# Expert stage, activation loads and the guard's steps rearranged in a cross-attention and expert kernel

## The chip, the cores and the metric

One core of one Trainium2 chip runs the whole program. The metric is the device time of one execution in microseconds (us). TensorE multiplies matrices, VectorE, ScalarE and GpSimd do the elementwise work, and SyncE here only starts transfers. The profile calls them PE (with PEld for its weight loads), DVE, ACT, POOL and SP; a q behind a name is the engine's own sequencer or DMA queue.

## The reference

32 batches of 100 rows by 128 go through cross-attention of 16 heads against a context of 1444 rows each, and then through a layer with 8 experts, of which each row uses one:

```python
x = x + _L0_xattn_ref(_layernorm(x), ctx_1024, wq, wk, wv, wo, bo)
x = x + _L0_ffn_ref(_layernorm(x), centroids, ln_g, ln_b, W1, b1, W2, b2)
...
assign = argmax(x @ centroids.T)            # one expert for each row
xn = (x - mean) * rsqrt(var + 1e-5) * ln_g[e] + ln_b[e]
y  = x + relu(xn @ W1[e] + b1[e]) @ W2[e] + b2[e]
```

The experts' hidden width is 512. The residual of the second line is added to y once more, so that each output row is the sum of an expert's product, its bias `b2` and a row that was computed before the experts.

## The kernel before

**Attention.** The 32 batches run through a software pipeline. Each batch has 16 units: TensorE computes scores (L1125), ScalarE takes their exponentials (L552), TensorE weighs the values with them (L1164). Between the units TensorE does small jobs for neighbouring batches, in the order of the list `JOBS`: keys of the next batch in three parts (K0, K1, K2, L1062), its values (V0 to V2, L1081), the norm and query of the batch after that (T, Q), and output, routing and placing of the batch before (OT at L1095, OX, O, R0, R1, R2). All jobs share one PSUM bank, `AUX_BANK`. A job may start only when VectorE has emptied the bank of the job before (`aux_free`), and VectorE takes the jobs in the same written order: an instruction of VectorE that waits holds up every job behind it.

Keys and queries are written to SBUF in three bfloat16 parts and are laid out for the scores by transfers within SBUF. SyncE starts them: six for the queries (L444) and six for the keys (L439), once for each half of a batch. SyncE's queue is in written order too. Its `batch` waits until half the units of a batch are scored, starts the next batch's query operand, the last third of its context (L432) and its first key operand, then two thirds of the context after that, and, when all 16 units are scored, the second halves of both operands.

The activations x lie in `x_s`. Batches 0 to 2 are loaded at the very start, and the other 29 in one transfer that stands among the `ROW_LOADS` (L427), ahead of the first `batch` of SyncE. VectorE waits for it once, between batch 0 and batch 1.

**Last rows.** Rows of a batch are put by expert into `y_dram` with an indirect transfer of GpSimd (L352). Free rows behind the experts' ranges are filled by eight transfers (L499). After batch 31 the chain of its rows stands alone: sum and inverse of the softmax are judged by a guard (`judge_sums`, L803 to L806), whose verdict goes through TensorE (job B0, L1240) to a flag (`raise_flag`, L812, L814), by which each engine decides whether a safer second pass is wanted. It isn't with these inputs. Then VectorE writes the table of the 32 tiles (L916 to L936): their first row in `y_dram` and their expert.

**Experts.** 32 tiles of 128 rows, in 8 sets of buffers (`TB`) with 4 for the output (`OB`). SyncE loads the tile's rows (L527) and weights W1 (L530), each after reading the table into a register (L526, L529). From the ninth tile on ScalarE issues the weights of the odd tiles (L598). TensorE transposes tile k+2 (L1302), VectorE applies gain and shift (L1020), TensorE computes the hidden layer of tile k+1 (L1312), ScalarE its relu (L591), and TensorE the result of tile k (L1326). VectorE adds `b2` to it (L1031, `finish`), GpSimd adds the residual (L409) and stores the tile by an indirect transfer (L412), both in `tile_out`. The output's landing (`out_stored`) frees the buffers for VectorE (four tiles later) and for SyncE's loads (eight tiles later).

## Time and profile before

| | us |
|---|---|
| median of 3 runs (941.37 to 944.04) | 942.67 |
| the profiled execution, its own time | 942.64 |
| its span in the trace | 940.8 |
| TensorE busy | 851.2 (90%) |
| ScalarE busy | 609.5 (65%) |
| VectorE busy | 512.9 (55%) |
| GpSimd busy | 293.1 (31%) |

A row of the page gives busy time in us and the mean of one instruction in ns; a row of the timeline gives start, length, engine, line, operation and operands, how many instructions it merges, and in brackets the idle time of the engine before it with what ended it. Matmuls are pipelined, so that lengths of neighbouring groups overlap: distances between starts are safer to read. The attention takes the span up to about 831 us, the last rows go to about 846 us, the experts to 934 us, and the rest is the last transfer and the end of the program.

### The profile page before, as it was taken

How to read it: one execution, taken by the hardware profiler on the slowest of the kernel's cores; microseconds unless marked ns; L12 is line 12 of the kernel's file. 1: busy time of each engine (PE TensorE's matmuls, PEld its weight loads, DVE VectorE, ACT ScalarE, POOL GpSimd, SP SyncE). 2: the span in 40 equal slices, each digit the busy share in tenths (PEclk: the TensorE clock that was granted, in tenths of full speed). 3: DMA queues.
4: the chain of work that ended last, by engine and by line, in shares of the span. 5: the costliest groups of instructions: out<-in, count | busy, mean ns of one | idle time of the engine just before them, and what ended most of it. 6: DMA issues, size and time to landing. Idle time of an engine off the chain costs nothing.

```text
span 940.8 us, 38834 instructions
## 1 busy us (share of the span) xinstructions
PE 851.2 (90%) x14337; PEld 562.1 (60%) x14338; DVE 512.9 (55%) x1666; ACT 609.5 (65%) x643; POOL 293.1 (31%) x524
## 2 busy tenths in 40 slices
PE   5799999999999999999999999999999999937993
PEld 3456656566656556656565666666666666627893
DVE  6355665655556556656556556565565665452231
ACT  2467777777676776767676767767677677723451
POOL 3123323232232333232222332223333222222664
PEclk8899999999999999999999999999999999977997
DMA  7655555656555555555555565555555555666661
GB/s 180 151 133 132 124 125 141 141 140 143 133 126 125 139 140 131 134 126 128 122 136 141 140 142 136 130 124 134 140 134 136 128 129 123 180 178 201 197 189 29
DMA packets 145327, 130.78 MB, mean 139 GB/s; under 512 B 66754, under 2 KB 131341, under 8 KB 145164
## 3 DMA queue, kind: packets, MB, share of 16 engines
q1 hardware_dynamic: 139000, 121.58, 53.6%
q0 software_dynamic: 3136, 5.08, 2.0%
q10 hardware_dynamic: 3156, 3.69, 1.3%
q8 instruction: 19, 0.31, 0.1%
q14 instruction: 16, 0.13, 0.0%
HBM read 41.24 MB, written 8.68 MB: 53 GB/s over the span
## 4 chain that ended last, share of the span: by engine, by line
PE 62%; DVE 14%; issue 10%; POOL 5%; SPq 5%; DMA 2%; DVEq 1%; POOLq 0%; ACT 0%; ACTq 0%
PE ps L1164 20%; PE ps L1125 12%; PE ps L1081 11%; PE ps L1062 10%; DVE arena L674 3%; DVE arena L683 3%; POOL out_x L412 3%; POOL arena L409 2%; SPq L444 1%; PE ps L1088 1%; PE ps L1073 1%; SPq L427 1%; DVE arena L704 1%; PE ps L1068 1%; PE ps L1106 1%
## 5 line engine op out<-in xcount | busy, mean ns | idle before, releaser
L552 ACT ACTIVATE arena<-ps 128x1200 f32<-128x1200 f32 x512 | 571.4, 1169 | 252.1 <-PE ps L1125 251.9
L1164 PE MATMUL ps<-arena 128*17 128x200 f32 x6144 | 311.7, 336 | 0.0
L1164 PEld LDWEIGHTS ps<-arena 128*17 128x17 f32 x6144 | 154.5, 97 | 127.0 <-issue 60.7
L1125 PE MATMUL ps<-arena 64*128 64x100 bf16 x6144 | 195.4, 206 | 5.1 <-DMA arena<-arena 3.1
L1125 PEld LDWEIGHTS ps<-arena 64*128 64x128 bf16 x6144 | 156.0, 94 | 54.6 <-issue 25.6
L308 POOL TENSOR_TENSOR arena<-arena 128x512 bf16<-128x512 f32 (+1 forms) x96 | 106.2, 1106 | 223.0 <-DVE arena L690 223.0
L1062 PE MATMUL ps<-arena,wk_s 128*128 128x512 f32 (+1 forms) x192 | 106.2, 637 | 16.7 <-DMA arena<-in_ctxT 9.0
L704 DVE COPY arena<-ps 128x512 f32<-128x512 f32 (+1 forms) x96 | 62.0, 646 | 101.1 <-PE ps L1081 101.1
L1081 PE MATMUL ps<-wv_s,arena 128*128 128x128 f32 (+1 forms) x768 | 116.2, 291 | 0.0
L674 DVE CAST arena<-ps 128x512 bf16<-128x512 f32 (+1 forms) x96 | 63.2, 659 | 94.1 <-PE ps L1062 94.1
L352 POOL DMA_INDIRECT y_dram<-row,slot_i x32 | 33.9, 1061 | 228.9 <-DVE slot_i L794 211.4
L1081 PEld LDWEIGHTS ps<-wv_s,arena 128*128 128x128 f32 (+1 forms) x768 | 91.9, 187 | 19.6 <-issue 10.6
L591 ACT ACTIVATE arena<-ps,arena 128x128 f32<-128x128 f32 x128 | 36.6, 368 | 59.3 <-PE ps L1312 59.3
L683 DVE TENSOR_TENSOR arena<-ps,arena 128x512 f32<-128x512 f32 (+1 forms) x96 | 63.2, 659 | 8.5
L1062 PEld LDWEIGHTS ps<-arena,wk_s 128*128 128x128 f32 x192 | 29.2, 192 | 35.1 <-DVE run L795 11.5
L690 DVE CAST arena<-arena 128x512 bf16<-128x512 f32 (+1 forms) x96 | 39.4, 411 | 3.2
L412 POOL DMA_INDIRECT out_x<-arena x32 | 31.7, 992 | 28.1 <-POOL arena L409 26.1
L1312 PE MATMUL ps<-arena 128*128 128x128 f32 x256 | 36.6, 289 | 4.3 <-DVE arena L1020 4.2
L1326 PE MATMUL ps<-w_s,arena 128*128 x256 | 35.7, 284 | 2.0 <-ACT arena L591 1.9
L1312 PEld LDWEIGHTS ps<-arena 128*128 128x128 f32 x256 | 33.0, 201 | 6.0 <-DVE arena L1020 5.7
L1326 PEld LDWEIGHTS ps<-w_s,arena 128*128 128x128 f32 x256 | 32.0, 196 | 4.1 <-issue 3.8
L1020 DVE TENSOR_SCALAR arena<-ps,arena 128x128 f32<-128x128 f32 x32 | 13.1, 409 | 33.2 <-PE ps L1302 18.2
(111 smaller groups left out, 612.8 us busy)
## 6 DMA issues: line engine op xcount, KB each, us to landing
arena<-arena SPq DMA_DIRECT2D x192, 192.0 KB, 3.9
arena<-arena SPq DMA_DIRECT2D x192, 169.0 KB, 3.4
arena<-in_ctxT SPq DMA_DIRECT2D x64, 256.0 KB, 3.6
arena<-arena SPq DMA_DIRECT2D x380, 25.0 KB, 1.9
arena<-in_ctxT SPq DMA_DIRECT2D x32, 210.0 KB, 2.6
arena<-in_pack SPq DMA_DIRECT2D x20, 259.0 KB, 2.8
arena<-y_dram SPq DMA_DIRECT2D x32, 128.5 KB, 2.6
arena<-in_pack ACTq DMA_DIRECT2D x12, 259.0 KB, 3.4
```

The costliest lines, as they stand in the source:

```text
L308: nc.gpsimd.tensor_tensor(kparts[par][:, 2, m0:m0 + mn], krest[j][:, 0:mn], kparts[par][:, 1, m0:m0 + mn], ALU.subtract).then_inc(k_split, 1)
L412: nc.gpsimd.indirect_dma_start(out.rearrange("b n d -> (b n) d"), bass.IndirectOffsetOnAxis(ap=y_t[j][:, 2 * D:2 * D + 1].bitcast(I32), ax ...
L552: nc.scalar.activation(probs[u % PSLOTS], ps[:, r:r + UB, 0:4 * N], ACT.Exp, scale=SCALE)\
L674: nc.vector.tensor_copy(kparts[par][:, 0, m0:m0 + mn], ps[:, bank, 0:mn]).then_inc(k_steps, 1)
L683: nc.vector.tensor_tensor(krest[j][:, 0:mn], ps[:, bank, 0:mn], kparts[par][:, 0, m0:m0 + mn], ALU.subtract)\
L704: ins = nc.vector.tensor_copy(va[:, t0:t0 + whole, :, 0:VW - 1], ps[:, bank, 0:whole * D].rearrange("m (t p d) -> m t p d", t=whole, p=HP) ...
L1062: nc.tensor.matmul(ps[:, bank, 0:mn], wk_s[:, :], ctx_s[:, m0:m0 + mn], start=True, stop=True)\
L1081: last = nc.tensor.matmul(ps[0:mn, bank, k * D:(k + 1) * D], ctx_s[:, t * P:t * P + mn], wv_s[:, :], start=True, stop=True)
L1125: return nc.tensor.matmul(ps[:, bank, c * N:(c + 1) * N], ks[t // HT][rows, j, t % HT * P:(t % HT + 1) * P], qs[t // HT][rows, j, :], star ...
L1164: last = nc.tensor.matmul(ps[q:q + VW, O_BANK, c:c + 2 * N], va[:, t, p, :], probs[u % PSLOTS][:, k, i * 2 * N:(i + 1) * 2 * N], start=(t ...
L1312: ins = nc.tensor.matmul(ps[:, HIDDEN[j % 2] + c // 2, (c % 2) * P:(c % 2 + 1) * P], w[:, c * P:(c + 1) * P], f_x[j % 2], start=True, stop ...
L1326: last = nc.tensor.matmul(o, f_h[j % 2][:, c, :], w[:, c * D:(c + 1) * D], start=(c == 0), stop=(c == FC - 1))
```

## The change

**Experts.** VectorE now adds residual and `b2` into `f_o` before the result is there, waits for itself, and then adds the result from PSUM. GpSimd only issues the indirect store, and its 32 tiles are written out instead of looped. SyncE loads all weights. It has no second read of the table: the expert is `row // REGION`, with `REGION` enlarged from 3584 to 4096 rows and a ninth, empty set of weights for the row that means "no tile". ScalarE issues no transfer there.

**Activations.** The start loads four batches (0 to 3) instead of three. The other 28 come in four pieces of seven batches, all started by SyncE within its first `batch`: two behind the first key operand, one behind the two thirds of context, one at its end, behind the second key operand. VectorE waits for all four between batch 0 and batch 1, where it waited for the one transfer.

**Guard.** The second step of `judge_sums` no longer waits for itself at once: `row_variance` stands between it and the third. `raise_flag` comes after `row_norm`, and its transpose on TensorE writes PSUM bank 0 with a semaphore of its own, outside the jobs' order.

```diff
@@ tile_out (GpSimd)
-                nc.gpsimd.tensor_tensor(f_o[j % OB], f_o[j % OB], y_t[j][:, D:2 * D], ALU.add).then_inc(f_o_done, 1)
-                met()
-                pool.wait_ge(f_o_done, k + 1)
...
-            with pool.Fori(0, TILES // TB) as i:
-                for j in range(TB):
-                    tile_out(i * TB + j, j)
+            for k in range(TILES):
+                tile_out(k, k % TB)
@@ finish (VectorE)
-                dve.wait_ge(f_y_ps, k + 3)
-
                 if stores is not None:
                     dve.wait_ge(out_stored[j % OB], stores * 16)
-                nc.vector.tensor_tensor(f_o[j % OB], ps[:, 4 + j % 2, 0:D], b2_s[:, bass.ds(expert, 1), :].squeeze(1),
-                                        ALU.add).then_inc(f_half, 1)
+                nc.vector.tensor_tensor(f_o[j % OB], y_t[j][:, D:2 * D], b2_s[:, bass.ds(expert, 1), :].squeeze(1),
+                                        ALU.add).then_inc(f_o_done, 1)
+                dve.wait_ge(f_o_done, k + 1)
+                dve.wait_ge(f_y_ps, k + 3)
+                nc.vector.tensor_tensor(f_o[j % OB], f_o[j % OB], ps[:, 4 + j % 2, 0:D], ALU.add).then_inc(f_half, 1)
@@ tile (SyncE)
-                if reused is None or j % 2 == 0:
-                    expert = sp.value_load(table[0:1, 0, bass.ds(k, 1)], min_val=0, max_val=E - 1)
-                    sp.dma_start(w_t[j], pack[bass.ds(expert, 1)].squeeze(0)).then_inc(w_loaded[j], 16)
+                sp.dma_start(w_t[j], pack[bass.ds(row // REGION, 1)].squeeze(0)).then_inc(w_loaded[j], 16)
@@ batch (SyncE)
                 key_operand(b + 1, other, 0)
+                if kind == "first":
+                    load(X_LOADS, X_LOADS + 2)
...
                     context(b + 2, 1)
+                if kind == "first":
+                    load(X_LOADS + 2, X_LOADS + 3)
...
                 key_operand(b + 1, other, 1)
+                if kind == "first":
+                    load(X_LOADS + 3, X_LOADS + 4)
@@ VectorE, between batch 0 and 1
-            for name in ("x1", "rank", "run"):
+            for name in ("x1", "x2", "x3", "x4", "rank", "run"):
                 dve.wait_ge(loaded[name], 16)
@@ VectorE, after batch 31
             judge_sums()
-            row_variance()
+            row_norm(B - 1, rlink)
             raise_flag()
-            row_norm(B - 1, rlink)
```

The order of instructions shows three places. SyncE in the first batch, before; L427 are the loads, L444 and L439 the query and key operands, L432 the context:

```order
L427 DMA run<-in_first_row 100x8
L427 DMA x_s<-in_x 100x29x128
L427 DMA ids_s<-in_ids 100x32
L427 DMA pad_s<-in_pad_row 128x257
L444 DMA arena<-arena 16x8x100 [waits sc_ps1,sc_ps0,q_split]
L444 DMA arena<-arena 16x8x100 x5
L432 DMA arena<-in_ctxT 128x420 [waits aux_ps]
```

and in the changed kernel (loads L428, context L433, operands L445 and L440):

```order
L428 DMA pad_s<-in_pad_row 128x257
L445 DMA arena<-arena 16x8x100 [waits sc_ps1,sc_ps0,q_split]
L445 DMA arena<-arena 16x8x100 x5
L433 DMA arena<-in_ctxT 128x420 [waits aux_ps]
L440 DMA arena<-arena 16x8x768 [waits k_split]
L440 DMA arena<-arena 16x8x768 x5
L428 DMA x_s<-in_x 100x7x128 x2
L433 DMA arena<-in_ctxT 128x512 [waits aux_ps] x2
L428 DMA x_s<-in_x 100x7x128
L445 DMA arena<-arena 16x8x100 [waits sc_ps1,sc_ps0]
L445 DMA arena<-arena 16x8x100 x5
L440 DMA arena<-arena 16x8x676 [waits k_split]
L440 DMA arena<-arena 16x8x676 x5
L428 DMA x_s<-in_x 100x7x128
```

The large load has left the place ahead of the first operands, and its last piece now stands behind everything that the first batch issues.

SyncE in the loop over the expert tiles, two tiles before (L527 rows, L530 weights):

```order
L526 ISA [waits out_stored0]
L526 TENSOR_LOAD table
L526 ISA x2
L527 ISA
L527 DMA arena<-y_dram 128x257
L529 ISA
L529 TENSOR_LOAD table
L529 ISA x2
L530 ISA
L530 DMA arena<-in_pack 128x518
L526 ISA [waits out_stored1]
L526 TENSOR_LOAD table
```

and one tile in the changed kernel (L534 rows, L535 weights):

```order
L533 ISA [waits out_stored1]
L533 TENSOR_LOAD table
L533 ISA x2
L534 ISA
L534 DMA arena<-y_dram 128x257
L535 ISA
L535 DMA arena<-in_pack 128x518
```

Of a tile's steps the second read of the table is gone, and the weights are now in every tile.

VectorE in the expert loop, one tile before (L1020 gain and shift, L1031 the addition of `b2`):

```order
L1020 TENSOR_SCALAR arena<-ps,arena 128x128 [waits w_loaded2,f_T_ps]
L1025 TENSOR_LOAD table
L1025 ISA x2
L1031 ISA [waits out_stored0,f_y_ps]
L1031 TENSOR_TENSOR arena<-ps,b_s 128x128
```

and in the changed kernel:

```order
L1015 TENSOR_SCALAR arena<-ps,arena 128x128 [waits w_loaded2,f_T_ps]
L1020 TENSOR_LOAD table
L1020 ISA x2
L1024 ISA [waits out_stored0]
L1024 TENSOR_TENSOR arena<-arena,b_s 128x128
L1028 TENSOR_TENSOR arena<-arena,ps 128x128 [waits f_y_ps,f_o_done]
```

The wait for the result moved from the first addition to a second one, which is new.

## Rows read from the trace of the kernel before

**Rows 1.** Windows: span, busy us by engine, clock, DMA share, GB/s.

```profile
44.00:46.00 2.00, 2.00 (x40) 1.36 (x40) 1.53 (x3) 1.26 (x2) 0.32 (x1) 0.51 1.07 224
60.00:85.30 25.30, 24.07 (x436) 15.30 (x439) 15.13 (x49) 17.86 (x18) 7.60 (x14) 1.00 0.57 135
860.00:920.00 60.00, 55.30 (x463) 52.27 (x462) 18.92 (x54) 30.85 (x109) 37.21 (x52) 1.00 0.69 202
```

**Rows 2.** Timeline of the experts, GpSimd: one period, and the last store.

```profile
886.16 0.99 POOL L412 DMA_INDIRECT out_x<-arena  x1 [0.85 <-POOL arena L409]
887.18 0.46 POOL L409 TENSOR_TENSOR arena<-arena 128x128 f32<-128x128 f32 x1
888.50 0.99 POOL L412 DMA_INDIRECT out_x<-arena  x1 [0.86 <-POOL arena L409]
...
932.73 0.99 POOL L412 DMA_INDIRECT out_x<-arena  x1 [0.85 <-DMA out_x<-arena]
```

**Rows 3.** Timeline of the experts, TensorE: hidden layers six and seven, last results.

```profile
863.88 1.06 PE L1312 MATMUL ps<-arena 128*128 128x128 f32 x8
...
865.78 1.06 PE L1312 MATMUL ps<-arena 128*128 128x128 f32 x8
...
922.27 1.06 PE L1312 MATMUL ps<-arena 128*128 128x128 f32 x8
923.16 1.95 PE L1326 MATMUL ps<-w_s,arena 128*128 x16
```

**Rows 4.** Timeline of the first batch, all engines.

```profile
27.21 6.52 SPq L427 DMA_DIRECT2D ids_s<-in_ids  x1
...
39.36 0.59 SPq L432 DMA_DIRECT2D arena<-in_ctxT  x1
...
42.33 1.60 PE L1062 MATMUL ps<-arena,wk_s 128*128 128x420 f32 x2 [4.58 <-DMA arena<-in_ctxT]
...
46.57 1.16 PE L1081 MATMUL ps<-wv_s,arena 128*128 128x128 f32 x8
...
48.51 3.75 SPq L444 DMA_DIRECT2D arena<-arena  x6
...
52.30 4.30 SPq L439 DMA_DIRECT2D arena<-arena  x6
...
54.52 0.69 DVE L674 CAST arena<-ps 128x512 bf16<-128x512 f32 x1 [1.30 <-PE ps L1062]
...
56.10 0.64 PE L1095 MATMUL ps<-ident_s,arena 128*100 128x128 f32 x4
```

**Rows 5.** The same jobs K2 and V1 one batch later.

```profile
68.33 0.97 PE L1062 MATMUL ps<-arena,wk_s 128*128 128x420 f32 x2
...
71.04 1.16 PE L1081 MATMUL ps<-wv_s,arena 128*128 128x128 f32 x8
```

**Rows 6.** Timeline of the last rows, VectorE.

```profile
836.32 0.17 DVE L753 BATCH_NORM_AGGREGATE r_mv<-r_stats 100x2 f32<-100x6 f32 x1
...
838.44 0.26 DVE L775 COPY yT<-ps 128x100 f32<-128x100 f32 x1 [0.32 <-PE ps L1106]
```

**Rows 7.** Timeline of SyncE's queue, first expert tiles.

```profile
847.10 0.36 SPq L527 DMA_DIRECT2D arena<-y_dram  x1
848.22 0.34 SPq L530 DMA_DIRECT2D arena<-in_pack  x1
849.32 0.33 SPq L527 DMA_DIRECT2D arena<-y_dram  x1
```

**Rows 8.** Timeline: a store by GpSimd beside two additions of VectorE.

```profile
843.11 1.06 POOL L352 DMA_INDIRECT y_dram<-row,slot_i  x1 [3.29 <-DVE slot_i L794]
843.29 0.41 DVE L924 TENSOR_TENSOR t_ge<-tile_row_s,t_cum 1x256 f32<-1x256 f32 x1
...
844.62 0.41 DVE L929 TENSOR_TENSOR t_ge<-t_ge,t_skip 1x256 f32<-1x256 f32 x1
```

**Rows 9.** Issues of transfers: operands, queue, count, KB each, median us to landing.

```profile
arena<-arena SPq DMA_DIRECT2D x192, 169.0 KB, 3.4
...
arena<-in_pack SPq DMA_DIRECT2D x20, 259.0 KB, 2.8
```

**Rows 10.** Waits of the expert stage: us in total, times, longest.

```profile
DVE arena L1020 <- DMA arena<-in_pack: 14.9, 9, 5.1
```

More of the change, by code:

```diff
@@ L70 @@
 ACT_TERMS = 4
+XB = (4, 11, 18, 25, 32)
 PSLOTS = 4
@@ L90 @@
     "last": [n for n in JOBS if n[0] in "OR" or n == "V2"],
-    "after": ["OT", "OX", "O", "B0", "R0", "R1", "R2"],
+    "after": ["OT", "OX", "O", "R0", "R1", "R2"],
     "again": ["T", "Q", "O", "R0", "R1", "R2"],
@@ L228, in build @@
         consts = [("wk", wk_s[:, :], wkT),
-                  ("x0", x_s[:, 0:3, :], x[0:3].rearrange("b n d -> n b d")), ("ident", ident_s[:, :], ident),
+                  ("x0", x_s[:, 0:XB[0], :], x[0:XB[0]].rearrange("b n d -> n b d")), ("ident", ident_s[:, :], ident),
                   ("wq", wq_s[:, :], wqT), ("wv", wv_s[:, :], wvT), ("bo", bo_s[:, :], bo),
@@ L232, in build @@
                   ("rank", rank_s[:, :], rank), ("run", run[:, :], first_row),
-                  ("x1", x_s[:, 3:B, :], x[3:B].rearrange("b n d -> n b d")),
                   ("ids", ids_s[:, :], ids), ("pad", pad_s[:, :], pad_row),
@@ L236, in build @@
                   ("prefix", prefix_s[:, :, :], prefix), ("tile_row", tile_row_s[:, :], tile_row),
+                  *((f"x{k + 1}", x_s[:, b0:b1, :], x[b0:b1].rearrange("b n d -> n b d"))
+                    for k, (b0, b1) in enumerate(zip(XB, XB[1:]))),
                   ("w2", w2_s[:, :, :], w2), ("b2", b2_s[:, :, :], b2)]
         QUERY_LOADS = (1, 6)
-        ROW_LOADS = (6, 14)
-        LATE_LOADS = (14, 18)
-        EXPERT_LOADS = (18, 20)
+        ROW_LOADS = (6, 13)
+        LATE_LOADS = (13, 17)
+        X_LOADS = 17
+        EXPERT_LOADS = (X_LOADS + len(XB) - 1, X_LOADS + len(XB) + 1)
         loaded = {name: sem for (name, _, _), sem in zip(consts, sems(" ".join(f"load_{c[0]}" for c in consts)))}
@@ L592, in hidden @@
                                          ps[:, HIDDEN[j % 2] + c // 2, (c % 2) * P:(c % 2 + 1) * P], ACT.Relu, bias=w_t[j][:, 2 + c:3 + c]).then_inc(f_hid, 1)
-            def weights(k, j, n):
-                act.wait_ge(f_hid, n)
-                expert = act.value_load(table[0:1, 0, bass.ds(k + TB, 1)], min_val=0, max_val=E - 1)
-                act.dma_start(w_t[j], pack[bass.ds(expert, 1)].squeeze(0)).then_inc(w_loaded[j], 16)
-            with act.Fori(0, TILES // TB - 1) as i:
+            with act.Fori(0, TILES // TB) as i:
                 for j in range(TB):
                     hidden(i * TB + j, j, i)
-                    if j % 2 == 0 and j:
-                        weights(i * TB + (j - 1), j - 1, (i * TB + j) * FC)
-                weights(i * TB + (TB - 1), TB - 1, (i * TB + TB) * FC)
-            for j in range(TB):
-                hidden(TILES - TB + j, j, TILES // TB - 1)
         @block.vector
@@ L803, in judge_sums @@
                 link(nc.vector.tensor_scalar(s_all[:, :], s_all[:, :], SUM_MAX, None, ALU.is_le))
-                link(nc.vector.tensor_scalar(s_inv_all[:, :], s_inv_all[:, :], INVERSE_MAX, None, ALU.is_le))
-                link(nc.vector.tensor_tensor(s_all[:, :], s_all[:, :], s_inv_all[:, :], ALU.mult))
+                nc.vector.tensor_scalar(s_inv_all[:, :], s_inv_all[:, :], INVERSE_MAX, None, ALU.is_le).then_inc(s_steps, 1)
+                row_variance()
+                dve.wait_ge(s_steps, 2)
+                nc.vector.tensor_tensor(s_all[:, :], s_all[:, :], s_inv_all[:, :], ALU.mult).then_inc(s_steps, 1)
+                dve.wait_ge(s_steps, 3)
                 nc.vector.tensor_reduce(ok_col[:, :], s_all[:, :], AX.X, ALU.min).then_inc(b_col, 1)
             def raise_flag():
-                n = job(B, "B0", "after")
-                dve.wait_ge(aux_ps, n + 1)
-                nc.vector.tensor_reduce(bok[:, :], ps[0:1, AUX_BANK, 0:N], AX.X, ALU.min).then_inc(aux_free, 1)
-                dve.wait_ge(aux_free, n + 1)
+                dve.wait_ge(ok_ps, 1)
+                nc.vector.tensor_reduce(bok[:, :], ps[0:1, 0, 0:N], AX.X, ALU.min).then_inc(b_ok, 1)
+                dve.wait_ge(b_ok, 1)
                 nc.vector.tensor_scalar(flag[:, :], bok[:, :], -1.0, 1.0, ALU.mult, ALU.add).then_inc(flag_ready, 1)
@@ L1237, in _ @@
             output(job(B, "O", "after"))
-            pe.wait_ge(aux_free, job(B, "B0", "after"))
             pe.wait_ge(b_col, 1)
-            nc.tensor.transpose(ps[0:1, AUX_BANK, 0:N], ok_col[:, :], ident_s[0:N, 0:N]).then_inc(aux_ps, 1)
+            nc.tensor.transpose(ps[0:1, 0, 0:N], ok_col[:, :], ident_s[0:N, 0:N]).then_inc(ok_ps, 1)
             rowsT(B - 1, job(B, "R0", "after"))
```

16 lines of the change are left out of this document (9 added, 7 removed).

## Prediction

> **What bounds the kernel now.** I read the windows first, to see which engine fills each stage, then the timeline of that stage on the engines that are near their limit. In the main loop TensorE is busy 24.07 of 25.30 us, at the full clock of 2.4 GHz (granted 1.00); nothing of the change touches that loop from batch 1 on, so its some 29 periods stay [rows 1]. In the expert stage TensorE is still busy 55.30 of 60 us, but that is an average over pipelined lengths. GpSimd shows the real pace: it goes from one store to the next in 888.50 − 886.16 = 2.34 us without a pause that another engine ends: 0.99 for the store, 0.46 for its addition, 0.86 of preparing the next store [rows 2]. TensorE at its own pace needs 865.78 − 863.88 = 1.90 us for a tile [rows 3]. So the experts are bound by GpSimd, whose last store begins at 932.73, while TensorE's last results begin at 923.16 [rows 2, 3]. In the first batch TensorE stands still for 4.58 us before job K2, because the context for it is issued only at 39.36: SyncE was held for 6.52 us by the small load behind the load of x in the queue (29 × 100 rows of 512 bytes, 1450 KB) [rows 4].
>
> **The experts.** GpSimd loses its addition (0.46 us). What is left is 0.99 + 0.86 = 1.85 us for a tile if the preparation can't overlap the store before, less if it can; either is below TensorE's 1.90 [rows 2, 3]. TensorE becomes the bound. VectorE gets one addition more, at some 0.3 us (the copy of 100 columns at 838.44 took 0.26 [rows 6]); it lies between gain-and-shift and the end of the result, where VectorE idles (18.92 us busy in 60 [rows 1]), so I take it at nothing. If that cover is gone it costs its own 0.3 us a tile.
> SyncE: rows to weights takes 848.22 − 847.10 = 1.12 us, weights to rows 1.10 [rows 7]. Of the 1.12 the transfer is 0.36; without the table read I put the rest at 0.25, the cost of a few register steps, so 0.6 us (bounds 0.36 and 1.12). A tile then takes 1.1 + 0.6 = 1.7 us, under 1.90. ScalarE's share of the weights was not on its path, its removal is worth nothing. What SyncE loses in help it gets back in the read it drops, but with 1.7 of 1.90 us its slack is small.
>
> The stage's start: the first weights are issued 1.12 − 0.6 = 0.5 us sooner after the first rows.
>
> The stage's end: TensorE's seventh hidden layer is at 865.78 now and the 32nd at 922.27 [rows 3]. With the start 0.8 us sooner (0.5, and 0.3 from the guard, below) the seventh is at 865.0. 25 tiles at 1.90 would bring the 32nd to 912.5. Some tiles will still wait for their weights: that wait is 14.9 us in 9 places now, 5.1 of it at the start [rows 10], and a weight load takes 2.8 us to land [rows 9], behind an output that has to land first. I add 0.05 us a tile, 1.3 us in all (bounds 0, and 0.2 a tile, 5 us, if half of the (14.9 − 5.1) us keeps its place), so the 32nd at 913.8. From the hidden layer to both results is 923.16 + 1.95 − 922.27 = 2.84 us; VectorE's addition with its wait about 0.5; then 0.86 to 1.0 of preparation. The last store begins at 913.8 + 2.84 + 0.5 + 0.95 = 918.1 instead of 932.73: **−14.6 us** (bounds −16 and −11), the guard's part in it. What comes after the last store stays.
>
> **Contention on SBUF.** The new addition reads both operands from SBUF while GpSimd prepares stores. An addition with two operands in SBUF that ran inside a store, at 843.29, took 0.41 us, and its like outside one, at 844.62, took 0.41 us too [rows 8]. I charge nothing. The Trainium skill, SBUF — State Buffer, section "SBUF: two separate sides", says that VectorE and GpSimd share one pair of ports as a lock, and that a VectorE operation with two SBUF inputs takes it against a GpSimd operation that reads SBUF; the later one waits for the whole of the other. By that rule the addition could lose up to the store's length in tiles where the two meet. The trace speaks against it, but with operands of one partition only. The case is a rival below.
>
> **The activations.** What goes: SyncE reaches the query operand when half of batch 0 is scored, not after the load. The context for K2 is issued some 6 us sooner (39.36 less 6.52, plus a bit of waiting for the scores) and lands before TensorE asks. The stall of 4.58 us goes. Behind it TensorE ran at half clock: granted 0.51 from 44 to 46 us, 1.2 GHz [rows 1]. K2 to V1 took 46.57 − 42.33 = 4.24 us against 71.04 − 68.33 = 2.71 us at full clock [rows 4, 5], so 1.5 us more go. Everything from K2 on is **6.1 us** sooner.
> What comes: the last piece of x is issued behind the second key operand. On the old clock of the trace these twelve transfers run from 48.51 to 52.30 + 4.30 = 56.60, and they are tied to the scores of batch 0, so they keep that place relative to TensorE [rows 4]. The piece is 350 KB. A key transfer of 169 KB lands 3.4 us after its issue [rows 9]; the big load moved 1450 KB in about 6.9 us, 210 KB each us, so 350 KB take 1.7 us, and behind the last key transfer the piece lands about 4.2 us after its issue, at 56.7 + 4.2 = 60.9. VectorE waits for it ahead of K0 of batch 1, which it took at 54.52. It then needs two operations of 0.69 before it frees the bank, and TensorE's next job, OT, which began at 56.10, waits [rows 4]: 60.9 + 1.5 = 62.4, a new stall of **6.3 us**, with everything behind VectorE's queue in it. It will be followed by half clock as well, 1.3 us by the same pair. And each piece may hold SyncE as the big one did, in proportion to its size: 6.9 × 350 / 1450 = 1.7 us, of which for the third piece, ahead of the query operand, up to 1.2 us delay the chain; I take 0.6, about half.
> Sum: −6.1 + 6.3 + 1.3 + 0.6 = **+2.1 us**. Bounds: if the piece lands 3.0 us after its issue, no SyncE time and no half clock, −6.1 + 5.1 = −1.0; if it lands after 5.5 us, with the full 1.2 and 1.5, +4.2. The fourth batch in the first load adds a third to it, 50 KB beside other loads: nothing.
>
> **The guard.** L753 now comes two steps of 0.2 us sooner, at 835.92 instead of 836.32, and the norm behind it too. But the flag's two steps, which lay in GpSimd's time, now stand ahead of the copy at 838.44 [rows 6], about 0.1 us. Net −0.3 us, bounds −0.4 and +0.2. It is in the start of the experts above.
>
> **Sum.** −14.6 + 2.1 = −12.5. The profiled execution took 942.64 us (span 940.8), and the median is 942.67, so I predict **930.1 us**.
>
> **Rivals.**
> A. *The new bound of the experts is later than TensorE.* Waits for weights or SyncE's 1.7 us grow, and a tile takes 2.05 to 2.2 us. 25 × (2.15 − 1.95) = 5 us more: about 935 (932.5 to 937). For it: 1.7 to 1.90 is near, transfers already are at 0.69 of their share and the same bytes must go in less time [rows 1]. Against: SyncE issues the first eight sets faster.
> B. *The front gains.* The last piece lands early and the clock holds: 3.1 us less than forecast, 927.0; with the stall gone entirely 942.64 − 14.6 − 6.1 = 921.9, for which the piece would have to land before it is issued, and I give that nothing.
> C. *The addition waits for the store, in every tile.* The cycle would be 0.99 store, 0.3 addition, 0.1 wait, 0.3 addition, 0.95 preparation: 2.64 us a tile. 25 × (2.64 − 1.95) = 17 us, so 947, **slower**. It decides from (12.5 / 25) + 1.95 = 2.45 us a tile. Against it: rows 8, and that the addition can slip ahead of the store in every other tile; then only about 1 us is lost, which lies in my range. This is the rule of the Trainium skill's page SBUF — State Buffer, above, at its worst.
> D. *GpSimd stays the bound.* If back-to-back stores need more than 1.85 us, say 2.2, the change gives back the addition only: 32 × (2.34 − 2.2) = 4.5, with 2.1 lost in front 940, **no change**. Against it: the 0.86 us of preparation is measured behind an addition it had to wait for, so it's an upper bound if anything.
>
> **How the numbers follow.** Forecast 0.62 (927.5 to 933), A 0.17, B 0.13, C 0.04, D 0.04. The range goes down to both good bounds together, 942.64 − 16 − 1.0 = 925.6, and up to where most of A is in: 925.5 to 936.5. A measurement of this kernel tells 0.3%, 2.8 us, from no change. Faster by more (forecast, A, B): 0.92. Within (D): 0.04. Slower (C): 0.04.
>
> **What would show it.** Right: no wait of TensorE before K2 in batch 0; a wait of VectorE for `x_s` of 5 to 7 us ahead of K0 of batch 1 and a stall of OT about as long, both near 50 to 56 us; steady tiles at 1.90 us between hidden layers; last store near 932.73 − 14.6 + 2.1 = 920; GpSimd idle between stores, ended by VectorE. Wrong: OT on time in batch 1 (then the front gained 6), stores of GpSimd back to back at over 1.9 us, tiles over 2 us apart, or a first addition longer than 0.3 us.

## The result and the profile after

| | before | after |
|---|---|---|
| median (6 runs each, us) | 943.22 (940.39 to 944.28) | 938.39 (935.17 to 939.98) |
| ratio | | 0.9947, 95% interval 0.9922 to 0.9972 |
| profiled execution: own time, span | 942.64, 940.8 | 938.41, 936.5 |
| last store of GpSimd begins | 932.73 [rows 2] | 928.44 |

The change gains 4.2 us in the profiled executions and 4.8 in the medians. I had forecast 12.5 and a range of 925.5 to 936.5. The side was right, the size was not, and 938.39 lies above the range. In the trace the last store was to begin at 932.73 − 14.6 + 2.1 = 920.2 (the prediction rounds it to 920). It begins at 928.44, so 8.2 us have to be found.

**The first batch.** SyncE's queue in the changed kernel. Columns: start, length, queue, line, operation, operands, number merged. L428 are the loads, L433 the contexts, L445 and L440 the query and key operands.

```profile
38.87 1.47 SPq L428 DMA_DIRECT2D x_s<-in_x  x2
40.38 4.07 SPq L433 DMA_DIRECT2D arena<-in_ctxT  x2
44.50 0.37 SPq L428 DMA_DIRECT2D x_s<-in_x  x1
44.97 5.42 SPq L445 DMA_DIRECT2D arena<-arena  x6
50.43 3.83 SPq L440 DMA_DIRECT2D arena<-arena  x6
54.30 0.53 SPq L428 DMA_DIRECT2D x_s<-in_x  x1
```

All engines in the same stretch, with what each waited for:

```profile
37.82 0.97 PE L1058 MATMUL ps<-arena,wk_s 128*128 128x420 f32 x2
...
40.53 1.16 PE L1077 MATMUL ps<-wv_s,arena 128*128 128x128 f32 x8
...
48.52 1.12 PE L1058 MATMUL ps<-arena,wk_s 128*128 128x512 f32 x2 [1.30 <-DMA arena<-in_ctxT]
...
59.72 0.69 DVE L668 CAST arena<-ps 128x512 bf16<-128x512 f32 x1 [12.53 <-DMA x_s<-in_x]
...
61.30 1.09 PE L1091 MATMUL ps<-ident_s,arena 128*100 128x128 f32 x4 [9.86 <-DVE arena L677]
```

K2 (37.82) no longer waits, where it waited 4.58 us [rows 4], and V1 follows it by 40.53 − 37.82 = 2.71 us, exactly the full-clock distance of [rows 5]. That half of the front went as forecast. But VectorE then waits 12.53 us for the last piece of `x_s`, and TensorE 9.86 us behind it. Behind that stall TensorE runs at half clock. Windows of the changed kernel: span, busy us by engine, granted clock, DMA share, GB/s.

```profile
54.00:56.00 2.00, 0.00 (x0) 0.00 (x0) 0.00 (x0) 0.00 (x0) 0.00 (x0) 0.99 1.08 209
56.00:58.00 2.00, 0.00 (x0) 0.00 (x0) 0.00 (x0) 0.00 (x0) 0.00 (x0) 0.50 0.82 171
...
64.00:66.00 2.00, 2.00 (x34) 1.22 (x26) 0.81 (x3) 0.22 (x1) 0.76 (x3) 0.50 0.03 8
66.00:68.00 2.00, 2.00 (x26) 0.93 (x26) 0.69 (x1) 2.00 (x2) 0.00 (x0) 0.95 0.07 13
```

From 56 to 66 us it is granted 0.50, that is 1.2 GHz, and full clock comes back soon after 66. K2 of the next batch is the point from which everything is steady:

```profile
75.50 0.97 PE L1058 MATMUL ps<-arena,wk_s 128*128 128x420 f32 x2
```

It was at 68.33 [rows 5], so the front (everything up to this K2) costs **7.2 us** where I forecast 2.1.

**The experts.** GpSimd in the steady stage, and at its end:

```profile
886.24 0.97 POOL L414 DMA_INDIRECT out_x<-arena  x1 [1.19 <-DVE arena L1028]
887.76 0.97 POOL L414 DMA_INDIRECT out_x<-arena  x1 [0.55 <-issue]
889.64 0.97 POOL L414 DMA_INDIRECT out_x<-arena  x1 [0.91 <-DVE arena L1028]
...
927.17 0.97 POOL L414 DMA_INDIRECT out_x<-arena  x1 [0.82 <-DVE arena L1028]
928.44 0.97 POOL L414 DMA_INDIRECT out_x<-arena  x1 [0.31 <-issue]
```

The stores now wait for VectorE's second addition (L1028). When nothing is waited for, the next store begins 928.44 − 927.17 = 1.27 us after the last one, with 0.31 between them: of the 0.85 of preparation seen before [rows 2] 0.31 is left where GpSimd has no addition of its own. Why it is less isn't shown. TensorE's hidden layers:

```profile
859.46 2.07 PE L1307 MATMUL ps<-arena 128*128 128x128 f32 x8 [1.53 <-DVE arena L1015]
...
869.03 1.06 PE L1307 MATMUL ps<-arena 128*128 128x128 f32 x8
...
874.72 1.06 PE L1307 MATMUL ps<-arena 128*128 128x128 f32 x8
...
924.03 1.06 PE L1307 MATMUL ps<-arena 128*128 128x128 f32 x8
```

These are layers 1, 4, 7 and 32. From the seventh to the last there are 25 tiles in 49.31 us, 1.97 us each (forecast: 1.95; before, 2.26 by [rows 3]). VectorE's two additions, grouped by line (count, busy us, mean ns, idle before):

```profile
L1024 DVE TENSOR_TENSOR arena<-arena,b_s 128x128 f32<-128x128 f32 x32 | 9.3, 292 | 14.1 <-issue 14.1
L1028 DVE TENSOR_TENSOR arena<-arena,ps 128x128 f32<-128x128 f32 x32 | 9.2, 287 | 2.6 <-PE ps L1321 1.5
```

L1024 reads both operands from SBUF and takes 292 ns on the mean, 293 at most. 24 of the 32 run wholly inside one of GpSimd's stores, as this one does inside the store of 887.76, and take no longer:

```profile
888.24 0.29 DVE L1024 TENSOR_TENSOR arena<-arena,b_s 128x128 f32<-128x128 f32 x1 [0.43 <-issue]
```

**Between attention and experts.** GpSimd's stores of the rows of batches 29 and 30 in the kernel before:

```profile
811.43 1.06 POOL L352 DMA_INDIRECT y_dram<-row,slot_i  x1 [6.79 <-DVE slot_i L794]
834.01 1.06 POOL L352 DMA_INDIRECT y_dram<-row,slot_i  x1 [10.24 <-DMA y_dram<-pad_s]
```

and of batches 29, 30 and 31 in the changed one, with SyncE's first expert transfers behind them:

```profile
818.58 1.06 POOL L357 DMA_INDIRECT y_dram<-row,slot_i  x1 [6.78 <-DVE slot_i L788]
842.13 1.06 POOL L357 DMA_INDIRECT y_dram<-row,slot_i  x1 [11.22 <-DMA y_dram<-pad_s]
...
850.86 1.06 POOL L357 DMA_INDIRECT y_dram<-row,slot_i  x1 [3.30 <-DVE slot_i L788]
```

```profile
854.86 0.35 SPq L534 DMA_DIRECT2D arena<-y_dram  x1
855.46 1.00 SPq L535 DMA_DIRECT2D arena<-in_pack  x1
857.24 0.33 SPq L534 DMA_DIRECT2D arena<-y_dram  x1
```

The store of batch 31's rows comes 8.73 us behind that of batch 30; before it was 843.11 − 834.01 = 9.10 ([rows 8] has 843.11), so the guard gained 0.37 us where 0.3 was forecast. Rows to weights is 0.60 us, as forecast. But batch 30's store waits for the pads, the filling rows that SyncE writes (L506; L499 before), and it comes 842.13 − 834.01 = 8.1 us later than before, 1.0 more than the front's shift.

### The profile page after: what moved, and what is told of

It is laid out like the page before. It is cut to its first block, busy times and chain, and to the rows that moved or that the text cites. A ratio compares the mean times of both kernels' runs of the same rounds, so it can differ in the third digit from the quotient of the medians.

```text
span 936.5 us, 38661 instructions
## 1 busy us (share of the span) xinstructions
PE 849.6 (91%) x14337; PEld 563.0 (60%) x14338; DVE 521.9 (56%) x1698; ACT 609.7 (65%) x642; POOL 278.3 (30%) x492
## 4 chain that ended last, share of the span: by engine, by line
PE 71%; DVE 14%; issue 7%; SPq 3%; DMA 3%; DVEq 1%; POOL 0%; ACTq 0%; ACT 0%; POOLq 0%
PE ps L1160 21%; PE ps L1121 13%; PE ps L1077 11%; PE ps L1058 10%; DVE arena L668 3%; DVE arena L677 3%; PE ps L1307 3%; PE ps L1321 3%; PE ps L1084 1%; PE ps L1069 1%; PE ps L1091 1%; DVE arena L698 1%; DMA y_dram<-pad_s 1%; PE ps L1064 1%; PE ps L1102 1%
## 5 line engine op out<-in xcount | busy, mean ns | idle before, releaser
L1091 PE MATMUL ps<-ident_s,arena 128*100 128x128 f32 x128 | 21.0, 288 | 10.8 <-DVE arena L677 9.9
## 6 DMA issues: line engine op xcount, KB each, us to landing
y_dram<-pad_s SPq DMA_DIRECT2D x8, 385.5 KB, 5.1
```

## The experiments

Four numbers of each trace are needed throughout. *Front* is the start of batch 1's K2. *Pads* is the distance from GpSimd's store of batch 29's rows to that of batch 30's, which waits for the pads' landing in every trace. *Guard* is the distance from there to batch 31's store. *Experts* is the distance from the first load of rows to the last store.

| kernel | median us | ratio to before (95%) | front | pads | guard | experts |
|---|---|---|---|---|---|---|
| before | 943.22 | 1 | 68.33 | 22.58 | 9.10 | 85.63 |
| before, again (g3) | 943.59, one run | | 69.13 | 22.55 | 9.12 | 85.61 |
| after | 938.39 | 0.9947 (0.9922 to 0.9972) | 75.50 | 23.55 | 8.73 | 73.58 |
| after, again (g4) | 936.29, one run | | 75.43 | 24.19 | 8.73 | 71.33 |
| e1 experts only | 933.95 | 0.9893 (0.987 to 0.9915) | 69.52 | 26.12 | 9.11 | 71.60 |
| e2 loads of x only | 951.26 | 1.0068 (1.0042 to 1.0094) | 75.89 | 25.60 | 9.11 | 85.65 |
| e4 guard only | 944.51, one run | | 67.98 | 24.07 | 8.73 | 86.12 |
| e3 wait behind batch 1 | 930.37 | 0.9845 (0.9813 to 0.9877) | 65.11 | 26.48 | 8.86 | 72.68 |
| f1 last piece earlier | 930.84 | 0.9877 (0.986 to 0.9893) | 69.38 | 24.44 | 8.74 | 72.50 |
| f2 e3, pieces behind contexts | 929.67 | 0.9868 (0.9849 to 0.9887) | 68.52 | 25.18 | 8.73 | 71.15 |
| f3 pads before weights | 934.49 | 0.9919 (0.9899 to 0.994) | 75.07 | 20.81 | 9.46 | 71.96 |
| f4 x one batch each, and f3 | 920.82 | 0.9786 (0.976 to 0.9812) | 61.62 | 21.58 | 8.74 | 72.74 |
| g2 x one batch each | 923.52 | 0.98 (0.9776 to 0.9823) | 62.61 | 23.80 | 8.86 | 72.35 |
| g1 f4 with a warm TensorE | 922.95 | 0.9789 (0.9765 to 0.9812) | 62.16 | 21.05 | 8.97 | 75.37 |

The medians of before, in the four sets of runs, lie between 941.96 and 944.98, so the ratios compare better than the medians.

### The three parts apart: e1, e2, e4

e1 has the change's expert stage alone:

```diff
-                nc.gpsimd.tensor_tensor(f_o[j % OB], f_o[j % OB], y_t[j][:, D:2 * D], ALU.add).then_inc(f_o_done, 1)
...
+                nc.vector.tensor_tensor(f_o[j % OB], y_t[j][:, D:2 * D], b2_s[:, bass.ds(expert, 1), :].squeeze(1),
+                                        ALU.add).then_inc(f_o_done, 1)
...
-                    expert = sp.value_load(table[0:1, 0, bass.ds(k, 1)], min_val=0, max_val=E - 1)
...
+                sp.dma_start(w_t[j], pack[bass.ds(row // REGION, 1)].squeeze(0)).then_inc(w_loaded[j], 16)
```

> The kernel before with the expert part alone (GpSimd's addition moved to VectorE, all weights by SyncE with the expert worked out from the row, REGION 4096). If the expert stage gave 12 us and the loss sits in the front of the changed kernel, this kernel takes 943.2 - 12 = 931 us, TensorE's expert tiles are 1.9 to 2.0 us apart, and its first batch reads like the kernel before (K2 waits about 4.6 us for the context). Rival, that the expert part brings less than 12 us by itself because something later in the program gives it back: 936 or more.

Measured: 0.9893. The stage itself is 85.63 − 71.60 = 14.0 us shorter. The whole gains 11.0 in the medians, so the time lies between the 931 of the theory and the 936 of the rival, and 9.2 in the profiled execution, where the pads took 3.5 us longer than in that of before and the front 1.2 (14.0 − 3.5 − 1.2 = 9.3).

e2 has the loads of `x` alone, with the wait for all four pieces ahead of batch 1:

```diff
+                if kind == "first":
+                    load(X_LOADS, X_LOADS + 2)
...
+                if kind == "first":
+                    load(X_LOADS + 2, X_LOADS + 3)
...
+                if kind == "first":
+                    load(X_LOADS + 3, X_LOADS + 4)
...
-            for name in ("x1", "rank", "run"):
+            for name in ("x1", "x2", "x3", "x4", "rank", "run"):
```

> The kernel before with the four late pieces of x alone. If the front is what lost time in the changed kernel, this one is slower by 7 us: 950, with VectorE waiting for x_s until about 59 us and TensorE's job OT of batch 1 standing still for 9 to 10 us. By the prediction's own sum it would be 2 us slower, 945.

Measured: 1.0068, 6.3 us slower, with the front at 75.89, VectorE waiting for `x_s` until 59.91 and OT standing still for 9.73 us. This part of the change is a loss by itself.

e4 has the guard alone (`row_variance` between the steps of `judge_sums`, `raise_flag` behind `row_norm`, the transpose to bank 0):

```diff
-                link(nc.vector.tensor_scalar(s_inv_all[:, :], s_inv_all[:, :], INVERSE_MAX, None, ALU.is_le))
...
+                nc.vector.tensor_scalar(s_inv_all[:, :], s_inv_all[:, :], INVERSE_MAX, None, ALU.is_le).then_inc(s_steps, 1)
+                row_variance()
...
-            row_variance()
+            row_norm(B - 1, rlink)
             raise_flag()
-            row_norm(B - 1, rlink)
```

> The kernel before with the guard's reordering alone. From GpSimd's late store of batch 30's rows to SyncE's first load of expert rows it takes 847.10 - 834.01 = 13.09 us before; in the changed kernel 12.73. If that 0.36 us is the guard's, it shows here too; by the prediction 0.3. A single time can't show it, the distance in the trace can.

Measured: one run, 944.51, which can't tell 0.3 us. The trace can: 8.73 us of guard, against 9.10 to 9.12 in the four traces with the old order (before twice, e1, e2). The guard is worth 0.37 us in such a trace; 1.5 us of pads hide it in this run. With the new order the stretch is mostly 8.73 to 8.97, and 9.46 in f3.

### The wait itself: e3

The changed kernel, where VectorE waits for the four pieces behind batch 1 (its turn prepares the rows of batch 3, which are in the first load; those of batch 4 are first read in the turn of batch 2). The four loads count on one semaphore.

```diff
+        for name in ("x2", "x3", "x4"):
+            loaded[name] = loaded["x1"]
...
-            for name in ("x1", "x2", "x3", "x4", "rank", "run"):
+            for name in ("rank", "run"):
...
+                dve.wait_ge(loaded["x1"], 64)
```

> The changed kernel, with one edit: VectorE waits for the four pieces behind batch 1 (whose activations are in the first load) instead of ahead of it; all transfers stay where they are. If the wait for the last piece is the whole loss, the stall of 9.9 us ahead of OT goes and with it the 1.8 us of half clock after it: 938.4 - 11.7 = 927. Rival, that the pieces hold SyncE and with it the operands of batch 1, so that TensorE stalls at the scores of the second half instead: 932 to 936, with a wait for the key operand in batch 1.

Measured: 0.9845. The front falls from 75.50 to 65.11, 10.4 us; the clock stays at 1.00 from 44 to 64 us, and OT (52.52) waits for nothing. The time lies between the theory's 927 and the rival's 932: pads took 26.48 us here, 3.9 more than before, and the wait shown below is left. SyncE issues the same things in the same order; only who waits for them changed. So the loss sat in that wait, with the half clock behind it. One loss is left:

```profile
40.18 4.39 SPq L435 DMA_DIRECT2D arena<-in_ctxT  x2
...
49.60 1.12 PE L1061 MATMUL ps<-arena,wk_s 128*128 128x512 f32 x2 [2.37 <-DMA arena<-in_ctxT]
```

The contexts stand behind the first two pieces in SyncE's queue, and TensorE waits 2.37 us for one of them.

### How late the last piece is: f1

The changed kernel, with its wait left in place and the last piece issued beside the third:

```diff
-                    load(X_LOADS + 2, X_LOADS + 3)
+                    load(X_LOADS + 2, X_LOADS + 4)
...
-                if kind == "first":
-                    load(X_LOADS + 3, X_LOADS + 4)
```

> The changed kernel, with one line moved: SyncE issues the fourth piece of x (seven batches) together with the third, ahead of batch 0's query operand, instead of behind the key operand. VectorE's wait for all pieces stays ahead of batch 1. Theory (what the changed kernel loses in front is VectorE waiting at 59.72 us for the piece that SyncE issued last, at 54.30): the piece is issued near 46, lands near 51, VectorE's first addition of batch 1 (L668) waits 2 to 4 us instead of 12.5 and TensorE's L1091 waits 2 to 4 instead of 9.9; with the half clock gone that is worth 6 to 8 us: 931 to 932. Rival (the SyncE queue is what is late; it is held by the rows of x wherever they stand, and the query and key operands of batch 0 are then issued some 2 us later and batch 1's after them): TensorE waits for operands instead, and the time stays at 936 to 939.

Measured: 0.9877, front 69.38, 6.1 us earlier. In time the theory's case, though VectorE waits 6.06 us where it had 2 to 4 (TensorE's 3.96 is at its edge), and the hold that the rival names is there too:

```profile
44.35 1.51 SPq L428 DMA_DIRECT2D x_s<-in_x  x2
45.97 7.14 SPq L445 DMA_DIRECT2D arena<-arena  x6
53.15 3.83 SPq L440 DMA_DIRECT2D arena<-arena  x6
```

```profile
53.44 0.69 DVE L666 CAST arena<-ps 128x512 bf16<-128x512 f32 x1 [6.06 <-DMA x_s<-in_x]
...
55.01 1.09 PE L1089 MATMUL ps<-ident_s,arena 128*100 128x128 f32 x4 [3.96 <-DVE arena L675]
```

The query operand behind one piece took 5.42 us to issue, behind two it takes 7.14, and behind none it took 3.75 [rows 4]: each piece of 350 KB holds SyncE's queue for **1.7 us**, the figure that I had worked out from the big load. It is not the same in every trace: in e3, with the same order of issues, the six behind one piece took 4.34 us, and the key operand's six behind them 4.56 instead of after's 3.83. The pieces, issued by 45.86, are there for VectorE only at 53.44, 7.6 us later, beside the operands' traffic; and the half clock is not gone: the granted clock from 52 to 60 us is 0.59 on the mean.

### Moving the hold: f2

e3, with the first two pieces moved behind the context thirds:

```diff
-                if kind == "first":
-                    load(X_LOADS, X_LOADS + 2)
...
-                    load(X_LOADS + 2, X_LOADS + 3)
+                    load(X_LOADS, X_LOADS + 3)
```

> The kernel of e3 (VectorE waits for the four pieces only behind batch 1), with the first two pieces of x moved from ahead of batch 0's context thirds to behind them, so that three pieces are issued in a row there. Theory (in e3 the second context third is issued 2.3 us after its operand was ready, because the two pieces ahead of it hold SyncE's queue, and TensorE's first context matmul of batch 1's K0 waits 2.37 us for it): that wait goes, and the time is 2 to 2.5 us below e3, 928. Rival (the hold only moves: the query operand of batch 0 is then issued 5 us late, and the score matmuls that need it wait as much or more): 930 to 933, with K0's wait gone and a new wait ahead of the scores.

Measured: 0.9868, no better than e3's 0.9845, and the front is 3.4 us later (68.52). The rival was right:

```profile
42.89 4.63 SPq L430 DMA_DIRECT2D x_s<-in_x  x3
47.62 5.71 SPq L447 DMA_DIRECT2D arena<-arena  x6
...
60.87 0.78 PE L1122 MATMUL ps<-arena 64*128 64x100 bf16 x24 [4.04 <-DMA arena<-arena]
```

K0 no longer waits, and the scores wait 4.04 us for operands instead. Three pieces of rows hold the queue for some 5 us wherever they stand in this batch.

### Taking the hold away: f4 and g2

The start loads three batches, and then each batch's turn loads one batch of `x`, ahead of its context thirds. VectorE waits for each batch's own rows.

```diff
-                if kind == "first":
-                    load(X_LOADS, X_LOADS + 2)
+                if more:
+                    sp.dma_start(x_s[:, bass.ds(b + XB, 1), :], x[bass.ds(b + XB, 1)].rearrange("b n d -> n b d"))\
+                        .then_inc(x_more, 16)
...
+                    if kind == "middle":
+                        dve.wait_ge(x_more, b * 16)
```

f4 has this and f3's edit below; g2 has it alone.

> The changed kernel with x loaded otherwise: three batches at the start (before: 32; changed: four), then one batch (b + 3) in each batch's turn, ahead of its context thirds, with VectorE waiting for each batch's own rows; the wait of f3 is in it too. Theory (SyncE's queue is held in proportion to the rows of x issued at once; 48 KB hold it for a few tenths of a us, and no piece is waited for): batch 0 starts 4.5 us earlier as in the changed kernel, nothing is given back at batch 1, so the steady batches run 5 to 6 us earlier than in the kernel before, and with the experts' 12 to 13 us the time is 924 to 927. Rival (each batch of the steady loop is bound by SyncE's issues, and one more of 48 KB a batch makes each of the 30 batches some 0.1 to 0.3 us longer): 3 to 9 us come back, 928 to 935, with the period of the batches longer than before's 26.3 us or so in the trace.

> The kernel of f4 without SyncE's wait for the pads' stores ahead of the second weights' loads; what is left against the changed kernel is the loading of x by one batch each. It parts f4's gain. Theory (the loading of x is worth the front's 13 to 14 us against the changed kernel, the pads' wait 2 to 4): from GpSimd's store of batch 29's rows to batch 30's it takes 23.5 to 26.5 us as in the other kernels without that wait, instead of 21.6, and the time is 923 to 925. Rival (in f4 the pads' wait did nothing, and the shorter distance is chance): 920 to 921.5 with a distance near 21.6.

Measured: f4 0.9786, the fastest of all kernels here (920.82 against 941.96 for before beside it), and g2 0.98. A piece of 50 KB costs the queue about half a microsecond (L454), and the context behind it is on time:

```profile
38.09 0.53 SPq L454 DMA_DIRECT2D x_s<-in_x  x1
38.67 2.73 SPq L430 DMA_DIRECT2D arena<-in_ctxT  x2
41.82 3.82 SPq L442 DMA_DIRECT2D arena<-arena  x6
```

The front is at 61.62, 6.7 us before the old kernel's and 13.9 before the changed one's. My −6.1 for the front without a new stall was nearly right. The rival, SyncE as the bound of the steady loop, fell: K2 of batches 2 and 30 are 793.70 − 86.81 = 706.89 us apart, and 800.82 − 93.54 = 707.28 in the kernel before, some 25.25 us a batch in both (the expectation's "26.3" is a slip of mine). f4's own theory asked for 924 to 927, and it came out 3 us lower. By the four distances its trace is 6.7 (front) + 1.0 (pads) + 0.4 (guard) + 12.9 (experts) = 21.0 us shorter than that of before; the theory had 5 to 6 for the front and nothing for pads and guard. g2 measures 923.52, as expected, with pads at 23.80. The intervals of f4 and g2 overlap (0.9786 and 0.98), so what the pads' wait adds here is seen in the traces (2.2 us of pads) and not in the times.

### The pads: f3, and the profiles taken again

The changed kernel, where SyncE starts the second weights (`w2` and `b2`, 2.5 MB) only behind the pads' landing:

```diff
             store_pads(1)
+            sp.wait_ge(pads_stored, E * 16)
             load(*EXPERT_LOADS)
```

> The changed kernel with one wait more: SyncE starts the loads of the experts' second weights (w2, b2) only when the pads' indirect stores have landed, so that they no longer run beside them. Theory (GpSimd's last row stores stand behind the pads, whose landing takes 18.4 to 21.7 us from issue in the traces so far, depending on what shares the DMA engines): the pads land sooner, GpSimd's store of batch 30's rows no longer waits for them, its distance from the pads' issue falls by 1 to 5 us, and so does the time: 933 to 937. Rival A (the pads' landing is bound by their own descriptors, not by the weights beside them): the distance stays at 18 to 21 us, and the time at 938. Rival B (the weights land late now): the first expert tiles wait for w2, and the time is 939 to 945.

Measured: 0.9919 against 0.9947 for after, each beside its own runs of before, with overlapping intervals: about 2.6 us, for which the times alone are weak evidence. The traces carry more: 2.7 us off the pads, of which the next stretch gives 0.7 back (9.46 for 8.73). Pads take 20.81, 21.58 and 21.05 in the three kernels with this wait (f3, f4, g1) and 22.55 to 26.48 in the eleven traces without it. Rivals A and B fell; nobody waits for the second weights. (The pads are eight plain transfers of SyncE, not indirect ones as the expectation calls them.)

> The kernel before, unchanged, profiled once more. The prediction took every duration from one execution. Theory (that one execution was a lucky one at the pads: from GpSimd's store of batch 29's rows to batch 30's it took 22.58 us, against 23.55 to 26.48 in the seven other profiles whose second weights load beside the pads): here 23.5 to 26.5 us. Rival (before is really shorter there than its variants): 22.6 again. The first expert load to the last store should again be near 85.6 us.

Here my theory fell: 22.55, not 23.5 or more. The kernel before seems to be really short there, while e1, e2 and e4, each with one part of the change, took 24.07 to 26.12 with the same transfers. What sets the pads' landing within the 22.6 to 26.5 stays open. The wait on the weights removes most of the spread, so they have a part in it, but not why one kernel gets 22.6 twice.

> The changed kernel, unchanged, profiled once more. Theory (the front's loss of 7.1 us is the change's, with the half clock's length as chance of about 1 us; the experts' start varies with the moment at which the full clock comes back): K2 of batch 1 at 74.5 to 76 instead of before's 68.33, steady expert tiles at 1.97 us, and from the first expert load to the last store 71 to 73.6 us. Rival (the front's 7.1 is mostly chance of one execution): K2 of batch 1 at 72 or earlier.

Measured: front 75.43 again (so the front's loss is the change's, no chance), experts 71.33 instead of 73.58, and 936.29 us, 2.1 below the first profile. The way to the same front is a little different: its start ran 1.0 us later, TensorE stood still for 7.61 us ahead of OT (62.02), and from there to K2 it took 13.41 us.

### The clock at the experts' start: g1

f4, with work for TensorE while it waits for the first rows:

```diff
+            for _ in range(30):
+                nc.tensor.matmul(ps[:, 4, 0:P], ident_s[:, :], ident_s[:, :], start=True, stop=True)
             pe.wait_ge(t_ready, 2)
```

> The kernel of f4 with 30 matmuls of the identity by itself (128x128) more on TensorE, between its last work for the guard (832.85 in f4) and the first turn of expert rows (840.98 in f4), into a bank that the experts' first result overwrites. At half clock they take 0.26 us each, some 7.8 us, in a stretch where TensorE waited 8.12 us. Theory (the experts' start loses its time to the clock: in every trace so far TensorE ran the first three hidden layers at 1.2 GHz and was granted full clock 6.6 to 8.8 us after the first one): the clock is back before the first hidden layer or within 2 us of it, the first hidden layers take 1.06 us instead of 2.08, and from the first hidden layer to the fourth it takes 5.7 to 6.5 us instead of 9.0: 918 to 919. Rival (behind the clock the weights' transfers and the chain through VectorE are as late): the first to fourth hidden layer stays at 8 us or more and the time at 920.8.

Measured: 0.9789, no gain on f4 (0.9786). Windows of g1, and its hidden layers 1, 2, 3 and 4:

```profile
838.00:844.00 6.00, 6.00 (x28) 6.00 (x29) 0.00 (x0) 0.00 (x0) 0.00 (x0) 0.50 0.52 150
844.00:846.00 2.00, 2.00 (x20) 2.00 (x19) 0.00 (x0) 0.00 (x0) 0.00 (x0) 1.00 0.85 226
```

```profile
837.88 9.87 PE L1328 MATMUL ps<-ident_s 128*128 128x128 f32 x60 [4.82 <-issue]
...
848.54 1.16 PE L1304 MATMUL ps<-arena 128*128 128x128 f32 x8 [0.68 <-DVE arena L1012]
850.31 1.16 PE L1304 MATMUL ps<-arena 128*128 128x128 f32 x8 [0.50 <-DVE arena L1012]
852.31 1.06 PE L1304 MATMUL ps<-arena 128*128 128x128 f32 x8
854.20 1.06 PE L1304 MATMUL ps<-arena 128*128 128x128 f32 x8
```

The same layers, first and fourth, in f4:

```profile
842.48 2.08 PE L1304 MATMUL ps<-arena 128*128 128x128 f32 x8 [1.06 <-DVE arena L1012]
...
851.52 1.06 PE L1304 MATMUL ps<-arena 128*128 128x128 f32 x8
```

The theory on the clock was right: from the first hidden layer to the fourth it takes 854.20 − 848.54 = 5.66 us at full clock, and 851.52 − 842.48 = 9.04 in f4, where the granted clock is 0.50 from 842 to 850 us, so half clock costs the start of the experts **3.4 us**. The rival, that transfers are as late behind the clock, fell: in f4 only the first of these tiles waits for its weights (4.53 us, before 842.02), and the three behind it wait for TensorE's own transposes. The edit failed by its size and place: TensorE came to it 4.8 us after its last work, not at once, and each float32 matmul appears as two (30 as x60), at half clock some 0.43 us for the pair (28 in 6.00 us) where I had 0.26, so that they took 9.87 us and the first hidden layer began at 848.54 instead of 842.48. What was won in clock went in lateness. A shorter series was not tried.

## Why the prediction was wrong

**The front: forecast +2.1, measured +7.2; 5.1 of the 8.2 us.** What went, went as said: no wait before K2, V1 2.71 us behind it. The step that failed is the one on SyncE's queue. I had the right hold, 1.7 us for each piece (f1 confirms it), and then charged 0.6 of it for the third piece alone, as delay of the chain. The first two pieces hold the second context third: the row of the two thirds ends at 44.45 and one such issue takes 0.43, so it was issued at 44.0, while it could have been at 41.7, when V1 was done (40.53 + 1.16), so 2.3 us. The third piece holds the query operand (5.42 instead of 3.75 us), another 1.7. These delay the key operand and with it the last piece, which is issued at 54.30 instead of 56.7 − 6.1 + 0.6 = 51.2: 3.1 us. To rounding it adds up: the query operand starts at 44.97 instead of 48.51 − 6.1 = 42.4 (2.6 later, though the scores that it waits for were done at 41.62 + 0.73 = 42.35), takes 1.7 longer, the key operand 0.5 less (3.83 for 4.30), and 0.6 was in the forecast. From its issue to OT I had 4.2 + 1.5 = 5.7; it was 61.30 − 54.30 = 7.0, so 1.3 more. OT thus comes 4.4 us later than forecast (61.30 instead of 56.9). With 9.86 us instead of 6.3 of standstill the half clock lasted longer: from OT to K2 it takes 75.50 − 61.30 = 14.20 us, before 68.33 − 56.10 = 12.23, so 2.0 where I had 1.3. That is 4.4 + 0.7 = 5.1, the whole miss of the front. The second profile (g4) parts it otherwise: OT at 62.02 is 5.1 later than forecast (1.0 of it because that execution started later), and 13.41 us from OT to K2 are 1.2 more than before, about the 1.3 of the forecast. So the late OT is the miss in both, and the 0.7 that the longer half clock adds is seen in one of the two only.

My lower bound for it (−1.0) and the upper (+4.2) both took the last piece's place in the queue as given "relative to TensorE". That was the hidden assumption: the queue itself had become later, so the bound was no bound.

**The stretch between: forecast −0.3, measured +0.6.** The guard's 0.37 is right (e4). The pads, which I had not named at all, took 1.0 us more (1.6 in the second profile). GpSimd's store of batch 30 waited for them before the change as well (10.24 us in that trace), so it was a wait on the path, and a wait for a transfer on the path needs a term and bounds: over the eleven traces here without f3's wait it spans 22.55 to 26.48, 4 us. What made it 1.0 us longer in this kernel stays open.

**The experts: forecast −14.6 with the guard, so 85.63 − 14.3 = 71.3 from the first load to the last store.** Measured 73.58, but 71.33 in the same kernel's second profile and 71.60 in e1; over the eight other traces of the changed stage (all but g1) it is 71.15 to 72.74. The mechanism is right in all its steps: tile 1.97 us for 1.95, rows to weights 0.60 for 0.6, both results to the last store 928.44 − 924.03 = 4.41 for 4.3. In after's profile the 2.3 us lie at the start: the first weights' issue took 1.00 us and the first hidden layer came 4.60 us after the first load (3.9 forecast, and 858.91 − 855.09 = 3.82 in the second profile), from it to the seventh at half clock at first took 15.26 us, where I kept before's 14.29, and the steady tiles gave 49.31 − 48.8 = 0.5. How long the clock stays at half there differs between executions (9.57 us from first to fourth hidden layer in after, 9.23 in its second profile, 8.60 and 8.89 in the two of the kernel before, 9.04 in f4). The size is thus right for most executions, and 2.3 us too good for this one; my bounds of −16 and −11 hold it.

**The rivals.** A (tile 2.05 or more) fell, 1.97. B was on the wrong side. C, the addition that waits for a store, fell: 292 ns on the mean over 32 tiles and 293 at most, also inside stores 0.97 us long. So the rule of the Trainium skill, SBUF — State Buffer, section "SBUF: two separate sides", does not show as a price in this pairing: neither L1024 nor the stores (0.97 us, 0.99 before) got longer. That rule speaks of GpSimd operations that read SBUF, and no run here tells whether the store counts as one. D fell with stores 1.27 us apart; that the time came out near its 940 is chance.

**The sum.** 5.1 (front) + 1.0 (pads) − 0.1 (guard) + 2.3 (experts' start and tiles) is 8.3, against 8.2 us missed. The parts' own experiments say the same: e1 gains 11.0 us and e2 loses 6.3, together −4.7 for a measured −4.8.

## What to carry to other kernels

A queue is a resource with a length: if a transfer of many short rows holds it for 1.7 us, everything behind it in the same queue is later by that, and so is the last thing in it that somebody waits for; sum the holds along the queue and not only at the place where the edit stands. Put a wait where the data is first read: here the wait for rows of batch 4 stood ahead of batch 1 and cost 10.4 us, and loading one batch in each turn made the question go away (g2, which has only that beside the change, is 2.0% below before). Before taking the pace of a stage from one profile, look for the waits on its path that end in a transfer, and for the stretches at half clock; both vary by 1 to 4 us between executions and kernels, and that is as large as the smaller terms of such a sum.

## What the runs showed of the hardware

- GpSimd's indirect stores follow each other in 1.27 us when it waits for nothing and has no addition between them (927.17 and 928.44 in after), although one takes 0.97 and its preparation was seen as 0.85 before [rows 2].
- A VectorE addition with two SBUF operands of 128 partitions takes 292 ns inside those stores (293 at most), and the one with a PSUM operand 287.
- 350 KB of `x` (rows of 512 bytes) hold SyncE's queue for 1.7 us a piece in after and f1 (3.75, 5.42 and 7.14 us for the six issues behind none, one and two), and for less, 0.6 us, at the same place in e3. Behind a piece of 50 KB no delay is seen (3.82 us in f4).
- TensorE at half clock makes the first three tiles of the experts 3.4 us longer (9.04 against 5.66); in g1 it had been busy without a pause from 837.88 when the granted clock was 1.00 from 844 on.
- The landing of the eight pad stores (385.5 KB each) is sooner, and steadier (20.81 to 21.58 for the distance *pads* in three traces, against 22.55 to 26.48 in eleven), when the 2.5 MB of second weights start behind it.
